# First context quarter requested from ScalarE's queue, and values products in the place of two dummy matmuls

## The chip, the cores and the metric

The kernel runs on all 8 cores of one Trainium2 chip (trn2), on two dies of four cores. Every core runs the same program on its own rows of the batch, and the cores don't talk to each other. The metric is the device time in microseconds of the slowest core. The engines are named PE (TensorE), DVE (VectorE), ACT (ScalarE), POOL (GpSimd) and SP (SyncE).

## The reference

Two layers over x (4 x 256 x 256) with a context of the same shape, cut here to what matters:

```python
x = x + L0_xattn(layernorm(x), ctx, ctx)   # retention-like cross attention, 2 heads of 128
x = x + L0_ffn(layernorm(x))               # 16 experts, top 6, and a shared one
x = x + L1_xattn(layernorm(x), ctx, ctx)   # softmax attention
x = x + L1_ffn(layernorm(x))               # quantised, SwiGLU
# L0_xattn
Q, K, V = (einsum('bshd,hde->bshe', t, Wh) for t in (xh, kh, vh))
scores = einsum('bshe,bthe->bhst', Q, K) / sqrt(hd) * decay
A = maximum(abs(scores.sum(axis=0)), 1)    # summed over the batch
O = einsum('hst,bthe->bshe', A, V)         # then norm, gate relu(x @ wg), product with wo
```

The change lies in L0_xattn alone: K and Q share Wh, so the kernel forms Wh Wh^T once and takes the scores from (x Wh Wh^T) and the raw context.

## The kernel before

Each core holds 32 rows of each of the 4 batch entries (128 tokens, one per partition) and the whole context, transposed: `ctxt[:, h, t]` has channel on the partitions, head h (128 channels) and t = 1024 context rows of the four batch entries. The kernel is written by hand, one instruction list for each engine, and engines meet through semaphores alone. The order within each list is the order of work.

SP issues all input transfers, in this order: x (line 396), Wh (397), the context of head 0 in two pieces of 256 KB, each of two batch entries (400, semaphores `ctxt_in[0]` and `ctxt_in[1]`), the context of head 1 in one piece of 512 KB (401, `ctxt_in[2]`), the constants (402), wo (403), wg (404), then the weights of the experts and of the last layer (412 to 434). It issues without waiting until its twelve buffers of expert weights are full.

PE starts with 8 dummy products (`warm`, line 948: 128 x 128 by 128 x 512, of zeros, in bank 3), turns the centred x (line 956, after DVE's norm of x) and Wh (963), runs one dummy, waits for ACT's copy of the turned Wh (line 836), forms the square of Wh for both heads (968), runs another dummy and waits for `ctxt_in[0]`. Then come two values products of head 0 (`values1`, line 976: context times Wh, 2 matmuls each, shown as 4 records since each matmul of f32 has two), the product Q (985), which waits for ACT's copy of the square (838), two more values products (after `ctxt_in[1]`), and the scores (996): head 0, then head 1 after `ctxt_in[2]`. After two more values products the scores, scaled by DVE (569) and ACT (850), are summed over the batch (1007, with the constants), then the gate (1011, with wg) follows, and the rest of the layer. In the experts PE works without a pause on lines 1067, 1079 and 1089; POOL (470) and ACT (797) split the weights ahead of it, and DVE at line 657 takes maxima of the last layer's weight rows as they land.

ACT's list begins with a wait for POOL's constants and an Exp on a small tile, which brings its function table in (line 834); its next work is the copy of the turned Wh. POOL copies the core's own context columns (line 490) once each head's context has landed: its first copy waits for `ctxt_in[0]` and `ctxt_in[1]`, the second for `ctxt_in[2]`.

Of the kernel before, what the change touches and what calls it, by code (L numbers as in the profile page):

```python
# [23 lines left out]
P = 128  # L24
B, S, D = 4, 256, 256
R = S // CORES
KD = D // P
HD = 128
H1 = D // HD
# [12 lines left out]
RAWS = 12  # L42
GUS = 5
WARM_START = 8
WARM_CST = 1
WARM_COPY = 1
WARM_GN = 1
NATIVE = 1
WARM_SCORES = 5
# [23 lines left out]
def columns(k):  # L73

    return UP if k else FIRST
# [30 lines left out]
def program(nc, x, consts, ctx_t, wh, wg, wo, moe_first, moe_up, moe_down, w1, w2, out):  # L106
    with ExitStack() as stack:
# [3 lines left out]
        def sem(name):  # L111
            return stack.enter_context(nc.semaphore(name))
# [23 lines left out]
        ctxt = arena[:, 0:KD * B * S].rearrange("p (c t) -> p c t", c=KD)  # L136
# [6 lines left out]
        wht_s = arena[:, 5888:6144].rearrange("p (h e) -> p h e", h=H1)  # L143
# [74 lines left out]
        ctxt_in = [sem(f"ctxt_in{i}") for i in range(3)]  # L218
# [18 lines left out]
        wht_copied = sem("wht_copied")  # L237
# [14 lines left out]
        whh_done = sem("whh_done")  # L252
# [88 lines left out]
        WHT_PS, WHH_PS, XT_PS, Q_PS = bank[6][:, 0:H1 * HD], bank[7][:, 0:H1 * HD], bank[4][:, 0:D], bank[5][:, 0:H1 * P]  # L341
# [52 lines left out]
        @block.sync  # L394
        def _(sp):
            sp.dma_start(xres[:], x).then_inc(x_in, 16)
            sp.dma_start(wh_s, wh).then_inc(wh_in, 16)
            for i in range(2):
                t = slice(i * 2 * S, (i + 1) * 2 * S)
                sp.dma_start(ctxt[:, 0, t], ctx_t[0:P, t]).then_inc(ctxt_in[i], 16)  # L400
            sp.dma_start(ctxt[:, 1, :], ctx_t[P:2 * P, :]).then_inc(ctxt_in[2], 16)
            sp.dma_start(cst[:], consts).then_inc(cst_in, 16)
            sp.dma_start(wo_s, wo).then_inc(wo_in, 16)
            sp.dma_start(wg_s, wg).then_inc(wg_in, 16)

            def up_weights(k):
                if k >= RAWS + NATIVE:
                    sp.wait_ge(w_lo, k - RAWS - NATIVE + 1)
                elif k >= RAWS:
                    sp.wait_ge(gu_done, k - RAWS + 1)  # L410
                w = columns(k) * KD
                sp.dma_start(up_raw[:, k % RAWS, 0:w], moe_up[k - 1] if k else moe_first).then_inc(raw_in[k % RAWS], 16)

            def down_weights(i):
                s = slice(i * W2PART, (i + 1) * W2PART)
                sp.dma_start(down_w[:, s, :], moe_down[:, s, :]).then_inc(down_in[i], 16)

            up_weights(0)
            for k in range(1, 8):
                up_weights(k)  # L420
            down_weights(0)
            for k in range(8, 12):
                up_weights(k)
            down_weights(1)
            for k in range(12, 15):
                up_weights(k)
            down_weights(2)
            for k in range(15, UNITS):
                up_weights(k)
            down_weights(3)  # L430
            sp.dma_start(w1n[:, 0:W1_SPLIT, :], w1[:, 0:W1_SPLIT, :]).then_inc(w1_in[0], 16)
            down_weights(4)
            sp.dma_start(w1n[:, W1_SPLIT:, :], w1[:, W1_SPLIT:, :]).then_inc(w1_in[1], 16)
            sp.dma_start(w2n[:], w2).then_inc(w2_in, 16)


            sp.wait_ge(sw_copied, 1)
            sp.dma_start(sw_dram, sw_rows[:]).then_inc(sw_out, 16)
            sp.wait_ge(sw_out, 16)
            sp.dma_start(sw_b[:], sw_dram.rearrange("r p -> (r p)").partition_broadcast(P)).then_inc(sw_in, 16)  # L440

            sp.wait_ge(y_ready, KD)
            sp.dma_start(out[:, P:], o4[:, P:]).then_inc(out_done, 16)
            sp.wait_ge(out_done, 16)
            sp.wait_ge(out_done_act, 16)
# [346 lines left out]
        def _(act):  # L792
# [37 lines left out]

            SCALE_AT = {15: range(0, 2), 16: range(2, 4), 17: range(4, 6)}

            act.wait_ge(consts_ready, 1)
            nc.scalar.activation(table[:], table[:], ACT.Exp)
            act.wait_ge(wht_turned, 1)
# [106 lines left out]
        def _(pe):  # L942
            mm = nc.tensor.matmul

            def warm(n, b):

                for _ in range(n):
                    mm(bank[b][:], zeros_b[:, 0:P], zeros_b[:], start=True, stop=True)  # L948
# [13 lines left out]
            for h in range(H1):  # L962
                last = nc.tensor.transpose(WHT_PS[:, h * HD:(h + 1) * HD], wh_s[:, h, :], ident)
            last.then_inc(wht_turned, 1)
            warm(WARM_CST, 3)
            pe.wait_ge(wht_copied, 1)
            for h in range(H1):
                last = mm(WHH_PS[:, h * HD:(h + 1) * HD], wht_s[:, h, :], wht_s[:, h, :], start=True, stop=True)
            last.then_inc(whh_done, 1)
            warm(WARM_COPY, 3)  # L970

            def values1(h, b, dst, o):

                for s in range(ST):
                    t = b * S + s * P
                    last = mm(dst[:, o + s * HD:o + (s + 1) * HD], ctxt[:, h, t:t + P], wh_s[:, h, :], start=True, stop=True)  # L976
                last.then_inc(v_done, 1)

            pe.wait_ge(ctxt_in[0], 16)
            values1(0, 0, V_PS[0][0], 0)  # L980
            values1(0, 1, V_PS[0][0], ST * HD)
            pe.wait_ge(whh_copied, 1)
            pe.wait_ge(xt_copied, 1)
            for h in range(H1):
                last = mm(Q_PS[:, h * P:(h + 1) * P], whh[:, h, :], xt[:, h, :], start=True, stop=True)
# [6 lines left out]
            for h in range(H1):  # L992
                if h:
                    pe.wait_ge(ctxt_in[2], 16)
                for b in range(B):
                    last = mm(SC_PS[h][b * R:(b + 1) * R, :], qs[:, h, b * R:(b + 1) * R],  # L996
                              ctxt[:, h, b * S:(b + 1) * S], start=True, stop=True)
# [6 lines left out]
            for h in range(H1):  # L1004
                for s in range(ST):
                    o = (h * ST + s) * R
                    last = mm(AT_PS[:, o:o + R], sco[:, h, s * P:(s + 1) * P], fold, start=True, stop=True)
            last.then_inc(folded, 1)
            pe.wait_ge(wg_in, 16)
            for c in range(KD):  # L1010
                last = mm(W_PS, xt[:, c, :], wg_s[:, c, :], start=c == 0, stop=c == KD - 1)
# [6 lines left out]
            for h in range(H1):  # L1018
                pe.wait_ge(v_copied[h], 2 + h)
                for s in range(ST):  # L1020
                    for b in range(B):
                        last = mm(O_PS[b * R:(b + 1) * R, h * HD:(h + 1) * HD], attn[:, h * ST + s, :],  # L1022
                                  val[:, h, b, s, :], start=s == 0, stop=s == ST - 1)
# [5 lines left out]
            for c in range(KD):  # L1029
                last = mm(BETA_PS, wrt[:, c, :], wob[:, c, :], start=c == 0, stop=c == KD - 1)  # L1030
# [7 lines left out]
            for i, cols in enumerate(PROJ_COLS):  # L1038
                for c in range(KD):
                    pe.wait_ge(wyt_copied[c], 1)  # L1040
                    last = mm(PROJ_PS[i], wyt[:, c, :], wog[:, c, cols], start=c == 0, stop=c == KD - 1)
# [65 lines left out]
            for c in range(KD):  # L1107
                last = nc.tensor.transpose(KEYS_PS[:, c * P:(c + 1) * P], ctx_own[:, c, :], ident)
# [47 lines left out]
            for q in range(ST):  # L1156
# [3 lines left out]
                for b in range(B):  # L1160
                    rows = slice(b * R, (b + 1) * R)
                    last = mm(SCORES[b][q], xn[rows, q * P:(q + 1) * P], keys[rows, :], start=True, stop=True)  # L1162
# [24 lines left out]
            for q in range(ST):  # L1187
                pe.wait_ge(prob_ready[1], q + 3)
                for l in range(ST):
                    last = nc.tensor.transpose(LAST_PT[q][:, l * P:(l + 1) * P], prob[:, B - 1, q, l * P:(l + 1) * P], ident)  # L1190
# [4 lines left out]
            for l in range(ST):  # L1195
                for b in range(B):
                    rows = slice(b * R, (b + 1) * R)
                    last = mm(PV_PS[rows, :], vals_t[:, l, rows], prob_t[:, b, l, :], start=False, stop=l == ST - 1)  # L1198
# [13 lines left out]
            for hf in range(2):  # L1212
                for dst, o, done in ((GATE4, 0, gate4_done), (UP4, I4, up4_done)):
                    for c in range(KD):
                        last = mm(dst[hf][:, 0:HALF4], xqt[:, c, :], w1q[:, c, o + hf * HALF4:o + (hf + 1) * HALF4],
                                  start=c == 0, stop=c == KD - 1)
# [3 lines left out]
            for part in range(HPARTS):  # L1220
                pe.wait_ge(hm_ready, part + 1)
                for i in range(2):
                    c = 2 * part + i
                    last = nc.tensor.transpose(HMT_PS[part][:, i * P:(i + 1) * P], hm[:, c * P:(c + 1) * P], ident)
# [4 lines left out]
            for c in range(C4):  # L1229
# [5 lines left out]
                for n in range(KD):  # L1235
                    last = mm(DN_PS[n], hqt[0:rows, c, :], w2q[0:rows, c, n * P:(n + 1) * P], start=False, stop=c == C4 - 1)
# [52 lines left out]
```

## Time and profile before

| | us |
|---|---|
| median of 3 runs | 78.69 (78.66 to 78.78) |
| the profiled execution, whole | 78.41 |
| span of the profiled execution, slowest core (5) | 76.6 |
| spans of all cores | 76.0 to 76.6 |
| busy on the slowest core: PE, DVE, ACT, POOL | 68.9, 42.6, 46.4, 45.9 |

The span runs from the first to the last instruction of one core; the profiled execution's own time is 1.8 us longer. Starts are counted from the span's start. The trace has one line for each instruction or merged group, with the time that its engine sat idle before it and who ended that. The chain of waits follows the work that ended last back to the start.

### The profile page before, as it was taken

To read this page: it belongs to the slowest core of one execution; us is meant where nothing else is said; L and a number is where in the kernel's file an instruction comes from. 1 tells how busy PE (TensorE), PEld (TensorE's weight loads), DVE (VectorE), ACT (ScalarE), POOL (GpSimd) and SP (SyncE) were. 2 spreads that over 40 slices of the span, in tenths; PEclk is the share of its full clock that TensorE was granted. 3 is DMA by queue.
4 is the path that set the end of the run, shared out by engine and by line. 5 is a ranking of instruction groups with operands and counts; after the bars stand their busy time and mean duration, and the time that the engine had idled before them with its cause. 6 is when DMAs were issued, how large, how long until landed. Compare 5 with 4: busy or idle time off the path is not lost.

```text
span 76.6 us, 1418 instructions; the slowest of 8 cores (76.0 to 76.6 us)
## 1 busy us (share of the span) xinstructions
PE 68.9 (90%) x463; PEld 53.3 (70%) x463; DVE 42.6 (56%) x128; ACT 46.4 (61%) x107; POOL 45.9 (60%) x66
## 2 busy tenths in 40 slices
PE   3985999999999999999999999999896969799860
PEld 1353969856599998999999999868643629254540
DVE  1430036366727656333335397997779838587650
ACT  5111363664999994682863123979879999560410
POOL 5130145569899999999999970039566505268000
DMA  0949999999999999999999984000004910000002
GB/s 9 150 159 338 287 320 339 332 309 289 322 300 339 367 316 364 320 310 314 324 324 313 354 295 160 15 0 9 0 4 80 361 72 0 0 0 0 0 9 69
DMA packets 5365, 15.08 MB, mean 197 GB/s; under 512 B 607, under 2 KB 1262, under 8 KB 5358
## 3 DMA queue, kind: packets, MB, share of 16 engines
q1 hardware_dynamic: 5214, 14.92, 60.9%
q8 instruction: 4, 0.07, 0.3%
q10 hardware_dynamic: 144, 0.07, 0.3%
q14 instruction: 3, 0.02, 0.1%
HBM read 14.85 MB, written 0.14 MB: 196 GB/s over the span
## 4 chain that ended last, share of the span: by engine, by line
PE 68%; DVE 11%; DMA 7%; ACT 5%; POOL 3%; issue 2%; SPq 1%; DVEq 0%
PE bank L1067 22%; PE bank L1089 15%; DMA arena<-ctx_t_dram 7%; PE bank L976 5%; PE bank L1079 4%; ACT arena L901 3%; PE bank L1055 2%; PE bank L1102 2%; PE bank L1162 2%; POOL arena L536 2%; PE bank L1198 1%; ACT w1q L803 1%; DVE arena L720 1%; PE bank L1030 1%; PE bank L1022 1%
## 5 line engine op out<-in xcount | busy, mean ns | idle before, releaser
L470 POOL TENSOR_TENSOR up_lo<-up_raw,up_hi 128x704 fp32r<-128x704 f32 x17 | 28.3, 1713 | 1.5 <-ACT up_hi L797 1.5
L797 ACT CAST up_hi<-up_raw 128x704 fp32r<-128x704 f32 x17 | 13.0, 786 | 2.4 <-DMA up_raw<-moe_up_dram 2.3
L1089 PE MATMUL bank<-down_w,hid_t 128*128 128x256 f32 x50 | 13.7, 385 | 0.0
L948 PE MATMUL bank<-zeros_b 128*128 128x512 bf16 x39 | 11.5, 422 | 1.2 <-DVE zeros_b L559 1.2
L643 DVE COPY hid_t<-bank 128x128 f32<-128x128 f32 (+1 forms) x18 | 6.1, 339 | 10.4 <-PE bank L1079 10.4
L1067 PE MATMUL bank<-up_hi,xt_hi 128*128 128x352 f32 x34 | 10.7, 396 | 0.0
L881 ACT ACTIVATE sg<-bank,rstd 128x176 f32<-128x176 f32 x18 | 7.3, 410 | 5.5 <-PE bank L1067 5.5
L1089 PEld LDWEIGHTS bank<-down_w,hid_t 128*128 128x128 f32 x50 | 8.3, 190 | 1.1 <-DVE hid_t L643 0.5
L1067 PE MATMUL bank<-up_hi,xt_lo 128*128 128x352 f32 x34 | 8.3, 324 | 0.0
L1067 PE MATMUL bank<-up_lo,xt_hi 128*128 128x352 f32 x34 | 8.2, 323 | 0.0
L948 PEld LDWEIGHTS bank<-zeros_b 128*128 128x128 bf16 x39 | 4.0, 108 | 5.6 <-issue 2.0
L1067 PEld LDWEIGHTS bank<-up_hi,xt_hi 128*128 128x128 f32 x34 | 6.1, 189 | 0.9 <-POOL up_lo L470 0.2
L635 DVE SCALAR_TENSOR_TENSOR hid<-bank,comb,sg 128x176 f32<-128x176 f32 x16 | 6.3, 393 | 0.8 <-ACT sg L881 0.7
L1067 PEld LDWEIGHTS bank<-up_lo,xt_hi 128*128 128x128 f32 x34 | 5.9, 188 | 0.0
L1067 PEld LDWEIGHTS bank<-up_hi,xt_lo 128*128 128x128 f32 x34 | 5.9, 188 | 0.0
L1079 PE MATMUL bank<-ident,hid 128*128 128x128 f32 x25 | 5.3, 272 | 0.0
L976 PE MATMUL bank<-arena 128*128 128x128 f32 x32 | 4.4, 281 | 0.9 <-DMA arena<-ctx_t_dram 0.9
L976 PEld LDWEIGHTS bank<-arena 128*128 128x128 f32 x32 | 4.0, 191 | 1.8 <-DMA arena<-ctx_t_dram 1.3
L463 POOL TENSOR_TENSOR rstd<-mv,half 128x1 f32<-128x1 f32 x5 | 2.9, 587 | 2.4 <-DVE mv L552 2.4
L901 ACT ACTIVATE arena<-bank,nmx 128x256 f32<-128x256 f32 x8 | 3.7, 478 | 0.6 <-DVE nmx L696 0.6
L1079 PEld LDWEIGHTS bank<-ident,hid 128*128 128x128 f32 x25 | 3.4, 140 | 0.6 <-DVE hid L635 0.2
L569 DVE TENSOR_SCALAR arena<-bank,rstd 128x256 f32<-128x256 f32 x1 | 0.5, 483 | 5.7 <-PE bank L996 5.7
(187 smaller groups left out, 121.4 us busy)
## 6 DMA issues: line engine op xcount, KB each, us to landing
up_raw<-moe_up_dram SPq DMA_DIRECT2D x17, 352.0 KB, 11.3
down_w<-moe_down_dram SPq DMA_DIRECT2D x5, 640.0 KB, 14.8
sw_b<-sw_dram SPq DMA_DIRECT2D x1, 960.0 KB, 5.5
w1n<-w_dram SPq DMA_DIRECT2D x1, 768.0 KB, 16.5
w2n<-w_dram SPq DMA_DIRECT2D x1, 704.0 KB, 20.3
w1n<-w_dram SPq DMA_DIRECT2D x1, 640.0 KB, 19.3
arena<-ctx_t_dram SPq DMA_DIRECT2D x2, 256.0 KB, 5.7
arena<-ctx_t_dram SPq DMA_DIRECT2D x1, 512.0 KB, 7.0
```

The lines of the kernel that those rows point to most:

```text
L463: nc.gpsimd.tensor_tensor(rstd[:, k:k + 1], mv[:, k, 1:2], half[:, 0:1], ALU.pow).then_inc(rstd_ready, 1)
L470: nc.gpsimd.tensor_tensor(up_lo[:, i, :], up_raw[:, k % RAWS, 0:KD * UP], up_hi[:, i, :].bitcast(F32), ALU.subtract).then_inc(w_lo, 1)
L635: nc.vector.scalar_tensor_tensor(out=out_cols, in0=g[:, EI:UP], scalar=share, in1=sg[:, e % 2, :], op0=ALU.mult, op1=ALU.mult).then_inc(hi ...
L643: nc.vector.tensor_copy(hid_t[:, e % HTS, 0:w], HT_PS[e % 2][:, 0:w]).then_inc(hid_copied, 1)
L797: nc.scalar.copy(up_hi[:, (k - NATIVE) % WBUFS, :], up_raw[:, k % RAWS, 0:KD * UP]).then_inc(w_hi, 1)
L881: nc.scalar.activation(sg[:, e % 2, :], GU[e % GUS][:, 0:EI], ACT.Silu, scale=rstd[:, 2:3]).then_inc(silu_done, 1)
L901: nc.scalar.activation(prob[:, b, q, :], SCORES[b][q], ACT.Exp, bias=nmx[:, b, q:q + 1], accum_out=sums[:, b, q:q + 1]).then_inc(exp_done, 1)
L948: mm(bank[b][:], zeros_b[:, 0:P], zeros_b[:], start=True, stop=True)
L976: last = mm(dst[:, o + s * HD:o + (s + 1) * HD], ctxt[:, h, t:t + P], wh_s[:, h, :], start=True, stop=True)
L1067: last = mm(GU[e % GUS][:, 0:UP], a[:, c, :], w[:, (e - NATIVE) % WBUFS, c * UP:(c + 1) * UP], start=k == 0, stop=k == 3 * KD - 1)
L1079: last = nc.tensor.transpose(HT_PS[e % 2][:, o:o + P], hid[:, j * P:(j + 1) * P], ident)
L1089: last = mm(ACC, hid_t[:, e % HTS, o:o + P], down_w[:, j, :], start=False, stop=j == CH - 1)
```

## The change

The first quarter of the context (head 0, batch entries 0 and 1) is requested by ACT as its first instruction, and no longer by SP; SP requests the second quarter with a call of its own. On PE the two dummies around the square of Wh are gone. In place of the first stands the first values product, with the wait for the first quarter ahead of it; the square of Wh and its wait for ACT's copy follow, and then the second values product. Where the values product is defined moves up with it.

```diff
@@ -42,8 +42,6 @@
 RAWS = 12
 GUS = 5
 WARM_START = 8
-WARM_CST = 1
-WARM_COPY = 1
 WARM_GN = 1
 NATIVE = 1
 WARM_SCORES = 5
@@ -395,9 +393,7 @@
         def _(sp):
             sp.dma_start(xres[:], x).then_inc(x_in, 16)
             sp.dma_start(wh_s, wh).then_inc(wh_in, 16)
-            for i in range(2):
-                t = slice(i * 2 * S, (i + 1) * 2 * S)
-                sp.dma_start(ctxt[:, 0, t], ctx_t[0:P, t]).then_inc(ctxt_in[i], 16)
+            sp.dma_start(ctxt[:, 0, 2 * S:], ctx_t[0:P, 2 * S:]).then_inc(ctxt_in[1], 16)
             sp.dma_start(ctxt[:, 1, :], ctx_t[P:2 * P, :]).then_inc(ctxt_in[2], 16)
             sp.dma_start(cst[:], consts).then_inc(cst_in, 16)
             sp.dma_start(wo_s, wo).then_inc(wo_in, 16)
@@ -830,6 +826,7 @@
 
             SCALE_AT = {15: range(0, 2), 16: range(2, 4), 17: range(4, 6)}
 
+            act.dma_start(ctxt[:, 0, 0:2 * S], ctx_t[0:P, 0:2 * S]).then_inc(ctxt_in[0], 16)
             act.wait_ge(consts_ready, 1)
             nc.scalar.activation(table[:], table[:], ACT.Exp)
             act.wait_ge(wht_turned, 1)
@@ -962,22 +959,19 @@
             for h in range(H1):
                 last = nc.tensor.transpose(WHT_PS[:, h * HD:(h + 1) * HD], wh_s[:, h, :], ident)
             last.then_inc(wht_turned, 1)
-            warm(WARM_CST, 3)
+            def values1(h, b, dst, o):
+
+                for s in range(ST):
+                    t = b * S + s * P
+                    last = mm(dst[:, o + s * HD:o + (s + 1) * HD], ctxt[:, h, t:t + P], wh_s[:, h, :], start=True, stop=True)
+                last.then_inc(v_done, 1)
+
+            pe.wait_ge(ctxt_in[0], 16)
+            values1(0, 0, V_PS[0][0], 0)
             pe.wait_ge(wht_copied, 1)
             for h in range(H1):
                 last = mm(WHH_PS[:, h * HD:(h + 1) * HD], wht_s[:, h, :], wht_s[:, h, :], start=True, stop=True)
             last.then_inc(whh_done, 1)
-            warm(WARM_COPY, 3)
-
-            def values1(h, b, dst, o):
-
-                for s in range(ST):
-                    t = b * S + s * P
-                    last = mm(dst[:, o + s * HD:o + (s + 1) * HD], ctxt[:, h, t:t + P], wh_s[:, h, :], start=True, stop=True)
-                last.then_inc(v_done, 1)
-
-            pe.wait_ge(ctxt_in[0], 16)
-            values1(0, 0, V_PS[0][0], 0)
             values1(0, 1, V_PS[0][0], ST * HD)
             pe.wait_ge(whh_copied, 1)
             pe.wait_ge(xt_copied, 1)
```

## Rows read from the trace of the kernel before

**Rows 1.** View of the cores: span and granted TensorE clock.

```profile
core 0: 76.0 us, clock 0.999
...
core 3: 76.4 us, clock 1.000
...
core 5: 76.6 us, clock 1.000
```

**Rows 2.** Chain of waits, core 5: start, length (us), engine and line.

```profile
1.70 5.56 DMA arena<-ctx_t_dram
...
7.30 1.16 PE bank L976 x8
8.46 0.45 PE bank L985 x4
8.91 0.89 PE bank L976 x8
9.80 1.00 PE bank L996 x16
...
11.89 0.81 PE bank L1007 x8
```

**Rows 3.** The same chain on core 0.

```profile
2.65 6.79 DMA arena<-ctx_t_dram
...
9.48 0.64 PE bank L996 x8
...
11.21 0.81 PE bank L1007 x8
```

**Rows 4.** The same chain on core 3.

```profile
1.25 3.60 PE bank L948 x8
...
9.07 1.13 PE bank L996 x16
...
11.28 0.81 PE bank L1007 x8
```

**Rows 5.** Timeline, core 5, POOL's copies of the own context (start, us, operation, [idle before]).

```profile
8.09 0.29 POOL L490 COPY arena<-arena 128x128 f32<-128x128 f32 x1 [3.63 <-DMA arena<-ctx_t_dram]
...
9.68 0.29 POOL L490 COPY arena<-arena 128x128 f32<-128x128 f32 x1 [1.30 <-DMA arena<-ctx_t_dram]
```

**Rows 6.** Timeline, core 5, from the start to the square of Wh.

```profile
0.79 1.28 ACT L834 ACT_TABLE_LOAD   x1 [0.79 <-PEq L1282]
...
0.80 0.38 SPq L396 DMA_DIRECT2D xres<-x_dram  x1
...
1.70 0.89 SPq L400 DMA_DIRECT2D arena<-ctx_t_dram  x2
...
2.64 0.43 SPq L401 DMA_DIRECT2D arena<-ctx_t_dram  x1
...
2.99 0.43 DVE L550 BATCH_NORM_STATS2 bn<-xres 128x6 f32<-128x256 f32 x1 [1.80 <-DMA xres<-x_dram]
...
4.59 0.38 PE L963 MATMUL bank<-ident,arena 128*128 128x128 f32 x2
...
4.81 0.38 PE L948 MATMUL bank<-zeros_b 128*128 128x512 bf16 x1
...
5.01 0.37 ACT L836 COPY arena<-bank 128x256 f32<-128x256 f32 x1 [2.72 <-PE bank L963]
...
5.98 0.38 PE L948 MATMUL bank<-zeros_b 128*128 128x512 bf16 x1
6.18 0.37 ACT L838 COPY arena<-bank 128x256 f32<-128x256 f32 x1 [0.80 <-PE bank L968]
```

**Rows 7.** Windows, core 5: stretch, length, five engines' busy time, PEclk, DMA share, GB/s.

```profile
3.50:4.00 0.50, 0.50 (x3) 0.16 (x2) 0.47 (x3) 0.00 (x0) 0.26 (x1) 1.00 0.00 0
4.00:4.50 0.50, 0.50 (x4) 0.27 (x3) 0.10 (x2) 0.00 (x0) 0.46 (x1) 1.00 0.00 0
```

**Rows 8.** Timeline, core 3, DVE: first reduction of w1's rows.

```profile
44.38 0.96 DVE L657 TENSOR_REDUCE sw_max<-w1n 128x3 f32<-128x768 f32 x1 [0.86 <-DMA w1n<-w_dram]
```

More of the change, by code:

```diff
@@ L964, in _ @@
             last.then_inc(wht_turned, 1)
-            warm(WARM_CST, 3)
[L966 to L969, printed above, removed]
-            warm(WARM_COPY, 3)
             def values1(h, b, dst, o):
@@ L980, in _ @@
             values1(0, 0, V_PS[0][0], 0)
+            pe.wait_ge(wht_copied, 1)
+            for h in range(H1):
+                last = mm(WHH_PS[:, h * HD:(h + 1) * HD], wht_s[:, h, :], wht_s[:, h, :], start=True, stop=True)
+            last.then_inc(whh_done, 1)
             values1(0, 1, V_PS[0][0], ST * HD)
```

## The prediction

> **What bounds the kernel now.** I read four views, in this order. The view of the cores: the slowest core (5) sets the 76.6 us span, core 3 is at 76.4 and core 0 at 76.0 [rows 1]; the clock is granted in full everywhere, so the cores differ by something that happens in their work. The chain of waits, core by core: core 5 does no work on its chain until 7.30, because PE waits for the first quarter of the context, issued at 1.70 and 5.56 us under way [rows 2]. Core 0's chain waits for a different transfer, the second half of the context (channels 128 to 255), issued at 2.65 and landing 6.79 us later at 9.44 [rows 3]. Core 3's chain is PE from its first dummy on, but its L996 block takes 1.13 us where core 5's takes 1.00 [rows 2, 4]: there too the second half of L996 stands for the second context half. After this stretch PE holds the chain through the experts, and the end comes a nearly fixed time after L1007: 76.6 - 11.89 = 64.7 us on core 5, 76.0 - 11.21 = 64.8 on core 0, 76.4 - 11.28 = 65.1 on core 3 [rows 1, 2, 3, 4]. So what the change brings is how much earlier L1007 starts on the slowest core.
>
> Two limits therefore stand one behind the other: the first quarter, felt on core 5, and the second half, which holds L996's second part (head 1) to about 9.5 to 9.7 on every core. On core 5 that half lands just before 9.68, where POOL's copy starts [rows 5]. It is not felt there: PE itself reaches head 1 only half-way through L996, at about 10.2.
>
> **The change, part by part.** Removed: two 512-column dummies. Core 5 has each of them 0.38 us long, at 4.81 and at 5.98, beside the wait for ACT's copies and, the second, ahead of the wait for the context [rows 6]. On core 5 they cost nothing; where PE is never short of data they are worth at most what the first eight take, 3.60 / 8 = 0.45 us each [rows 4].
>
> Added: one DMA issue on ACT. It is not in the trace at that place; SP's issues of the same kind took 0.38 to 0.45 us [rows 6]. If it comes first, the table load (1.28 us from 0.79) moves to about 1.2 to 2.5 and the first Exp behind it to 2.7, and ACT has nothing to do until 5.01 [rows 6]. That is hidden with 2.3 us to spare. Bounds: 0 and, if it all reached the path, 0.45. I take 0, since the nearest row is ACT's idle stretch.
>
> Moved on SP: every issue behind the one that left goes 0.47 us earlier (two issues of L400 in 0.89, L401 at 2.64) [rows 6]. The second quarter goes from 2.17 to about 1.70 and the second half from 2.64 to 2.17; constants, wo, wg and the first expert weights likewise. The bytes are the same, so landings move by anything from 0 to 0.47 us. ACT's request starts about 0.91 us before SP's did (0.79 against 1.70).
>
> The first quarter's landing on core 5, bounded: not earlier at all (7.26), or as long after its issue as now (0.79 + 5.56 = 6.35), or sooner still, 0.79 plus the 2.2 us from issue (0.80) to use (2.99) that x needs, that is 3.0. I take 6.35, from the row of the same transfer. From there on, with the durations of [rows 2], in which eight records of L976 add 0.89 and four 0.45: the old order had behind the quarter two products of values, Q, two more products and head 0 of the scores. The new one has the square of Wh (four records like Q's, 0.45) between the first and the second product, so the chain behind the quarter is 0.45 longer; ACT's copy of the square (0.37 [rows 6]) runs under the second product. PE is then 0.91 - 0.45 = 0.46 us earlier at the end of L996: 10.34 instead of 10.80. The limit behind it: on core 0 the second half lands at 9.44 and L996 ends at 10.12, 0.68 later [rows 3]; on core 5, where it lands at 9.64, that gives 10.32. The two agree, so core 5 gains 0.46 to 0.48 us, and a quarter that lands sooner than 6.3 adds nothing unless the second half moves too. The second quarter has landed by 8.05, when POOL's first copy is released [rows 5], in time for its products, which would start near 8.3.
>
> The other cores: core 0 already stands at this limit, so does core 3 but for the extra dummies. They gain only what the second half gains. So core 5 would end at 76.6 - 0.46 = 76.14, core 0 stays at 76.0, and core 3 at 76.4 becomes the slowest: -0.2 us. To this comes the shift of the SP queue, 0 to 0.47; I take 0.15, since all sixteen DMA engines carry a nearly full load once they run and the same bytes go through them. Sum: 0.2 + 0.15 = 0.35 us. The profiled execution took 78.41 in all, 1.8 more than its span, and the median is 78.69; I take the sum from the median: 78.69 - 0.35 = 78.34.
>
> What is late next: constants for L1007, wo for DVE's sums and wg for L1011 come on the same queue and were no wait on the chain at 11.89 [rows 2]; they would have to be there 0.5 us sooner. And in the experts, core 3's DVE already waited 0.86 us for the first w1 rows (L657) [rows 8]; it has 65.1 us behind L1007 where the others have 64.7 to 64.8, so some 0.35 of that wait is paid. A core that arrives 0.5 us earlier may meet the same limit: this is why I do not count more than 0.35.
>
> A rule of the Trainium skill bears on the moved transfer. In this trace x, issued at 0.80, is in use at 2.99, and between 3.50 and 4.50 core 5's DMA engines move nothing, though the context was asked for at 1.70 [rows 6, 7]. "DMA: Bandwidth & Descriptors", section "Issuing engines are not separate DMA queues", says that transfers issued from SP and ACT run on the same sixteen engines and interleave, and that the second issuer saves issue time alone; its section "Queues, rings and completion order" adds that a completion count waits for all earlier writes of that engine, across queues. By the first, the saving would be the 0.91 us of issue; by the second, x and Wh, which start PE's real work, could land later than now. What that would do here is the last rival.
>
> **The rivals.**
> (a) The whole DMA stream starts earlier. The empty microsecond at 3.5 to 4.5 [rows 7] looks like a latency of the first context packets; begun beside x, it may be hidden, and all later landings come the full 0.47 earlier. For: the hole stands while the whole context is asked for. Against: core 0 has the same landing of the second half as core 5 [rows 3, 5]. Time: 78.69 - 0.2 - 0.47 = 78.0.
> (b) The slowest core hardly gains, because w1 or the second half decides and other bytes take the room. For: core 3's wait [rows 8]. Time: 78.6 to 78.7.
> (c) The quarter lands no earlier than now, or the issue comes behind the table load (0.79 + 1.28 = 2.07, later than SP's 1.70), that is, the change does not do what it says. Then the square of Wh, which ran during the wait, stands behind it and adds its 0.45: core 5 ends at 77.05, time 78.69 + 0.45 = 79.14. It decides once the quarter lands later than 7.26 - 0.45 = 6.81 on core 5; before that the longer chain is paid for. For: half of the way from 6.35 to 7.26 is enough. Against: ACT is free at 0.79, and the table load belongs to the Exp behind the issue.
> (d) x and Wh are delayed by the quarter beside them. If x is caught by the empty microsecond and lands 1.5 us later, the norm, both transposes and all PE work wait. On core 5 the turn of Wh (two records from 4.59, 0.38 us) would end near 6.3 instead of 4.97, which is where the quarter is awaited anyway. Core 3's chain is PE's from 1.25, so it has no such wait to give; it would come to L996's end some 0.4 us late by the same lengths and end at 76.8: 78.69 + 0.2 = 78.9. It decides when x lands over 1.1 us later than now. Against: x is first in its queue. The page's rule named above is what this rival would follow.
>
> **How the numbers follow.** Forecast 0.50, (a) 0.17, (b) 0.20, (c) 0.06, (d) 0.07. Less than 0.2% (0.16 us) either way cannot be told from no change here. Faster: the forecast less 0.01 for its edge, (a), and 0.04 of (b), 0.70. Slower: (c) and (d) less 0.01 for their edge, 0.12. The rest, 0.16 of (b) and the two edges, is no change: 0.18. The forecast's own range is 78.15 to 78.55 (shift of the queue 0.34 down to a loss of 0.06). The stated range goes on to (a)'s 78.0 and just below and to (b)'s end at 78.75: 77.95 to 78.75; (c), (d) and the tail of (a) are left out.
>
> **What would show it.** Right: ACT's issue before its table load at about 0.8; on every core a POOL or PE wait for the second half just before head 1 of L996, at 9.2 to 9.6; L996 starting at or below 9.35 on core 5; L1007 at about 10.9 to 11.2 on all cores, and the spread of the cores' spans down from 0.6 us. Wrong: x in use after 4.0; PE at L976 starting at 7.2 or later with L968 behind it; L1007 earlier on all cores but spans unchanged, which would put the loss in the w1 wait at L657; or records of L976 at more than the 0.11 us each that they take now (eight in 0.89 [rows 2]), because PE idles earlier and its pace drops.

## The result and the profile after

The changed kernel is slower: 79.72 us median of four executions (79.4 to 79.78) against 78.71 us of the kernel before, ratio 1.0099 with the interval 1.0056 to 1.0141. I had forecast 78.34, with 77.95 to 78.75 as the range. The profiled execution took 79.78 us. Ratios, here and below, leave out executions in which a die was disturbed or which lay over 1.5% above the fastest of their kernel; a median given alone counts all. View of the cores (span from first to last instruction, mean granted TensorE clock), changed kernel:

```profile
...
core 3: 78.0 us, clock 1.000
core 4: 77.4 us, clock 0.998
core 5: 76.3 us, clock 1.000
...
```

Core 5, the slowest before, did get shorter (76.6 to 76.3). Core 3 went from 76.4 to 78.0 and sets the time [rows 1]. The other cores lie between 76.2 and 77.4. So a single core sets what the kernel lost. In each of the four executions at least one core spanned 77.6 us or more: core 3 in this one, core 4 in the next (78.0), core 5 in the third (77.6), cores 0, 2 and 6 in the fourth (77.8). The median core of each was at 76.3 to 77.0.

Chain of waits of core 3 (start, length in us, what), changed kernel:

```profile
0.80 3.53 DMA xres<-x_dram
...
5.54 0.66 PE bank L953 x2
6.20 0.43 PE bank L960 x2
6.63 0.85 PE bank L966 x4
7.48 0.85 PE bank L973 x4
8.33 0.85 PE bank L966 x4
9.19 0.85 PE bank L979 x4
10.04 1.14 PE bank L966 x8
...
13.27 0.81 PE bank L1001 x8
```

(L953 and L960 turn x and Wh, L966 are values products, L973 is the square of Wh, L979 is Q, L1001 what L1007 was; L990, the scores, is left out and takes 1.00.) Two things are new against [rows 4], where this core's chain ran through PE from its first dummy. The chain now begins with x, in use at 4.35. And groups of four products take 0.85 us where four took 0.45 [rows 2]: PE runs these at half pace, until about 10.4. L1001 starts at 13.27, L1007 started at 11.28 [rows 4]: 1.99 us late.

Timeline of core 3 up to PE's first useful work (start, us, operation, [idle before and what ended it]), changed kernel:

```profile
0.80 0.38 SPq L394 DMA_DIRECT2D xres<-x_dram  x1
0.80 0.41 ACTq L829 DMA_DIRECT2D arena<-ctx_t_dram  x1
...
1.24 1.28 ACT L831 ACT_TABLE_LOAD   x1 [1.24 <-PEq L1276]
...
1.25 3.59 PE L945 MATMUL bank<-zeros_b 128*128 128x512 bf16 x8 [1.25 <-DVE zeros_b L555]
...
4.35 0.43 DVE L546 BATCH_NORM_STATS2 bn<-xres 128x6 f32<-128x256 f32 x1 [3.16 <-DMA xres<-x_dram]
...
5.54 0.66 PE L953 MATMUL bank<-ident,xne 128*128 128x128 f32 x2 [0.70 <-DVE xne L560]
```

The two requests leave together at 0.80. x is in use 0.79 us later than on this core before (3.56). From x's use to its turn on PE it is 5.54 - 4.35 = 1.19 us of norm, and the eight dummies end at 4.84. So x may be used as late as 3.65 before PE idles. Before, the latest of the eight cores was at 3.56 and the mean at 3.22 (the first L550 record of each core). Now they are at 3.47 to 4.88, mean 4.18. PE idles 0.70 us here, 0.2 to 1.23 on the other cores but core 0.

Not every idle costs the pace. Timeline of PE on core 1, changed kernel:

```profile
1.25 3.60 PE L945 MATMUL bank<-zeros_b 128*128 128x512 bf16 x8 [1.25 <-DVE zeros_b L555]
6.07 0.41 PE L953 MATMUL bank<-ident,xne 128*128 128x128 f32 x2 [1.23 <-DVE xne L560]
```

It idles longest and yet is fast at once (two turns in 0.41 against 0.66), and ends at 76.7. The eighth dummy is still at 0.43 us, the 1.2 GHz level, on nearly every core; a dummy at 2.4 GHz takes 0.22. In the profiles of this study the fast pace came at 3.8 to 7.5 us on cores whose PE had worked all along. Where PE had idled it came as early on some and only at 9 to 10.7 on others.

What separates the two can be read from the trace's own record of the moment at which the full clock was granted. On core 3 this is 10.44, beside a first fast record at 10.46. On core 1 it is 5.57, in the middle of the idle from 4.84 to 6.07. On cores 4 and 6 it falls in the idle too (5.40 and 5.14), on core 7 just ahead of it (4.58). Core 3 is the one core whose idle of this length was over before a grant had come.

The granted-clock column, which reads 1.00 ahead of the first such record as well, does not show this. Windows of core 3 (stretch, length, busy us with the number of records for PE, PEld, DVE, ACT, POOL; PEclk, DMA share, GB/s), changed kernel, then the kernel before:

```profile
7.00:8.00 1.00, 1.00 (x7) 1.00 (x6) 0.00 (x0) 0.04 (x1) 0.29 (x1) 1.00 0.95 311
```

```profile
7.00:8.00 1.00, 1.00 (x12) 1.00 (x10) 0.00 (x0) 0.00 (x0) 0.00 (x0) 1.00 0.99 312
```

PE is busy throughout and PEclk is 1.00 in both, but 7 records stand where 12 stood. The pace has to be read from the records.

A second core lost elsewhere. Core 4, changed kernel: its timeline, DVE at the first reduction of w1's rows.

```profile
45.38 0.95 DVE L653 TENSOR_REDUCE sw_max<-w1n 128x3 f32<-128x768 f32 x1 [1.16 <-DMA w1n<-w_dram]
```

Its L1001 starts at 11.51, only 0.12 after L1007 before (11.39), but 77.4 - 11.51 = 65.9 us follow where [rows 1 to 4] give 64.7 to 65.1; w1's rows are waited for 1.16 us here and on core 7, against 0.86 in [rows 8]. Without core 3 the longest span would still be 77.4, 0.8 us above the 76.6 of before.

### The profile page after: what moved, and what is told of

It is laid out like the page before. It is cut to its first block, busy times and chain, and to the rows that moved or that the text cites. A ratio compares the mean times of both kernels' runs of the same rounds, so it can differ in the third digit from the quotient of the medians.

```text
span 78.0 us, 1414 instructions; the slowest of 8 cores (76.2 to 78.0 us)
## 1 busy us (share of the span) xinstructions
PE 70.8 (91%) x461; PEld 55.4 (71%) x461; DVE 42.6 (55%) x128; ACT 46.2 (59%) x107; POOL 45.9 (59%) x66
## 4 chain that ended last, share of the span: by engine, by line
PE 70%; DVE 12%; ACT 5%; DMA 5%; POOL 3%; issue 2%; DVEq 0%
PE bank L1061 21%; PE bank L1083 15%; PE bank L966 6%; DMA xres<-x_dram 5%; PE bank L1073 4%; ACT arena L898 2%; PE bank L1049 2%; PE bank L1096 2%; PE bank L1156 2%; POOL arena L532 1%; PE bank L1192 1%; ACT w1q L799 1%; DVE arena L716 1%; PE bank L1024 1%; PE bank L1016 1%
## 5 line engine op out<-in xcount | busy, mean ns | idle before, releaser
L945 PE MATMUL bank<-zeros_b 128*128 128x512 bf16 x37 | 11.0, 434 | 1.2 <-DVE zeros_b L555 1.2
L639 DVE COPY hid_t<-bank 128x128 f32<-128x128 f32 (+1 forms) x18 | 6.1, 340 | 10.6 <-PE bank L1073 10.6
L1061 PE MATMUL bank<-up_hi,xt_hi 128*128 128x352 f32 x34 | 10.7, 396 | 0.0
L966 PE MATMUL bank<-arena 128*128 128x128 f32 x32 | 5.7, 327 | 0.0
L966 PEld LDWEIGHTS bank<-arena 128*128 128x128 f32 x32 | 5.3, 243 | 0.5 <-issue 0.4
## 6 DMA issues: line engine op xcount, KB each, us to landing
up_raw<-moe_up_dram SPq DMA_DIRECT2D x17, 352.0 KB, 11.7
```

The lines of the kernel that those rows point to most:

```text
L639: nc.vector.tensor_copy(hid_t[:, e % HTS, 0:w], HT_PS[e % 2][:, 0:w]).then_inc(hid_copied, 1)
L1061: last = mm(GU[e % GUS][:, 0:UP], a[:, c, :], w[:, (e - NATIVE) % WBUFS, c * UP:(c + 1) * UP], start=k == 0, stop=k == 3 * KD - 1)
```

## The experiments

Each was compared with the kernel before on the same chip.

| run | median us | medians behind the ratio: this, before | ratio, 95% interval | PE idle before its fast pace, in the profiled execution |
|---|---|---|---|---|
| changed | 79.72 | 79.72, 78.71 | 1.0099, 1.0056 to 1.0141 | 0.2 to 1.23, one core crawls |
| request alone moved | 80.65 | 80.60, 78.77 | 1.0215, 1.0159 to 1.0271 | 0.61 to 0.93, five crawl |
| order alone | 80.27 | 80.09, 78.77 | 1.014, 0.9992 to 1.0288 | 0.95 to 1.66, two crawl |
| changed, ten dummies | 78.80 | 78.80, 78.77 | 1.0008, 0.9976 to 1.0041 | none (0.40 behind it), none crawls |
| before, six dummies | 80.28 | 79.95, 78.77 | 1.0141, 1.0067 to 1.0215 | 0.59 and 0.69, two crawl |
| request behind the Exp | 80.41 | none | none | 0.81, one crawls |
| Wh on ScalarE's queue, nine dummies | 79.08 | 78.78, 78.98 | 0.9992, 0.9945 to 1.0039 | at most 0.25, none crawls |
| before, ten dummies | 79.07 | 79.07, 78.98 | 1.0033, 1.0002 to 1.0064 | at most 0.25, none crawls |
| request moved, ten dummies | 79.11 | 79.09, 78.98 | 1.0013, 0.9968 to 1.0057 | at most 0.25, none crawls |
| changed, request later, a dummy | 79.07 | 78.77, 78.90 | 0.9947, 0.9892 to 1.0002 | 0.92, one crawls |
| the same, two dummies | 78.89 | 78.89, 78.90 | 0.9992, 0.9953 to 1.0031 | 0.48 (1.09 behind it), none crawls |
| changed again | 80.18 | 79.92, 78.90 | 1.0121, 1.0044 to 1.0198 | 0.35 to 1.21, two crawl |
| order alone, three dummies | 80.39 | 79.52, 79.77 | 0.9979, 0.9914 to 1.0044 | none (0.83 behind it), none crawls |

("Crawls": products at half pace to 9 us or later. Rows 2 to 5 of the table ran on one chip, rows 6 to 9 on a second, rows 10 to 12 on a third, and the last on a fourth, where the kernel before was itself slow.) Single late cores occur in the kernel before as well. With the clock granted in full, none of its 8 executions on the chip of rows 2 to 5 had a core at 77.6 us or more, but 5 of 12 on that of rows 10 to 12. The changed kernel had such a core in all seven of its own. The theory called A in the expectations is: the quarter beside x delays x, PE idles before its turn, and on some cores the fast pace then comes late. What was set against it stands in each expectation.

**The request alone** (old order, both extra dummies):

```diff
-            for i in range(2):
-                sp.dma_start(ctxt[:, 0, t], ctx_t[0:P, t]).then_inc(ctxt_in[i], 16)
+            sp.dma_start(ctxt[:, 0, 2 * S:], ...).then_inc(ctxt_in[1], 16)
...
+            act.dma_start(ctxt[:, 0, 0:2 * S], ...).then_inc(ctxt_in[0], 16)   # ACT's first
```

> The kernel before with the request alone moved: the first context quarter is issued by ACT as its first instruction, PE's list keeps its old order and both dummies. Theory A (x lands about 1 us later because the quarter shares the DMA engines with it, PE stands idle between its eighth dummy and the turn of x, and on some core it then works at half pace for microseconds): 79.4 to 79.9 us, x in use at 3.4 to 4.4, at least one core above 77.2 in every execution. Theory B (the two dummies that are gone let PE's pace drop): 78.2 to 78.7, as both dummies are here. Theory C (the later transfers are disturbed, and w1 comes late in the experts): 79.0 to 79.8, with waits of over 1 us at the first reduction of w1's rows and no half pace.

Measured: 80.65 us, worse than the whole change and above the range that I expected. x is in use at 4.32 in the mean. Chain of core 5, this kernel:

```profile
0.80 3.76 DMA xres<-x_dram
...
8.97 1.66 PE bank L975 x8
...
14.07 0.81 PE bank L1006 x8
```

Eight values products take 1.66 us against 0.89 in [rows 2], and the block that was L1007 starts at 14.07 instead of 11.89. Five of eight cores look like this and span 78.2 to 78.7; the three others end at 76.5, 76.5 and 77.3. The moved request is enough to make the loss.

**The order alone** (changed kernel, both quarters on SP as before):

```diff
-            sp.dma_start(ctxt[:, 0, 2 * S:], ...).then_inc(ctxt_in[1], 16)
+            for i in range(2):
+                sp.dma_start(ctxt[:, 0, t], ctx_t[0:P, t]).then_inc(ctxt_in[i], 16)
...
-            act.dma_start(ctxt[:, 0, 0:2 * S], ...).then_inc(ctxt_in[0], 16)
```

> The kernel before with PE's list of the changed kernel (first values product ahead of the square of Wh, no dummies around it), SP issuing both quarters as before. Theory A: x on time at 2.8 to 3.6, no idle PE before the turn of x, no core with a long half pace; the square of Wh stands behind the context wait, which costs up to 0.45 us on the cores that wait for the quarter and gains up to 0.5 on those that don't: 78.5 to 79.2 us. Theory B: 79.4 to 79.9, as the dummies are gone. Theory C: 78.5 to 78.9.

Measured: 80.27 us, far above the 78.5 to 79.2 of theory A, which had priced the wait but not the pace; theory B, the missing dummies, had come closer. The interval of the ratio, from three executions, still holds 1. x is on time (3.17 in the mean), but PE now stands at the quarter with the square of Wh queued behind it. Chain of core 0, this kernel:

```profile
1.70 5.14 DMA arena<-ctx_t_dram
...
6.88 1.22 PE bank L967 x4
...
13.71 0.81 PE bank L1002 x8
```

PE idled 1.19 us from 5.70 and crawls afterwards. Idle time in another place than before x's turn can bring the half pace too. In the kernel before, the square and the second extra dummy stood in this place. So theory B is right in one point: the dummies that were removed had covered a wait.

**The changed kernel with ten dummies**: `WARM_START = 10` for 8.

> The changed kernel with 10 dummies at the start instead of 8, so that PE has work until about 5.7 us, past the late x. Theory A: PE has no idle time before the turn of x, the half pace ends by 7 us on every core, and the spans of all cores fall to 75.8 to 76.6 save for a w1 wait: 78.2 to 78.7 us. Theory B: 79.2 to 79.8, since the two dummies that were removed stood elsewhere. Theory C: 79.2 to 79.8, with w1 waits.

Measured: 78.80 us, just above the range expected, ratio 1.0008: the loss is gone while x is as late as in the changed kernel (4.29 in the mean). Chain of core 1, this kernel:

```profile
1.25 4.45 PE bank L945 x10
...
6.28 0.45 PE bank L966 x4
...
11.61 0.81 PE bank L1001 x8
```

The norm is done by the time the tenth dummy ends, and the first products take 0.45. Cores 5 and 7 do wait for it, 0.40 and 0.38 us, but behind dummies that were already fast (from 5.06 and 4.63). This is the run that shows that the idle, not the late x as such, makes the loss: two dummies of 0.43 us each, which compute nothing, take the 1% back. All transfers are those of the changed kernel, so late weights alone cannot be what it lost.

**The kernel before with six dummies**: `WARM_START = 6`; x and all transfers as they were.

> The kernel before with 6 dummies at the start instead of 8, transfers untouched: PE ends its dummies near 4.0 us and stands idle until x is normalised (4.1 to 4.6), with x on time. Theory A: the gap alone is enough to bring the long half pace on one or more cores in most executions: 79.2 to 79.9 us. Theories B and C: the same as before, 78.5 to 78.8, because x, the dummies around the square of Wh and all transfers are untouched.

Measured: 80.28 us, ratio 1.0141 (79.95 for the executions behind it; I had expected 79.2 to 79.9). Chain of core 2, this kernel:

```profile
0.80 2.66 DMA xres<-x_dram
...
6.22 1.23 PE bank L968 x4
7.87 1.71 PE bank L976 x8
...
13.15 0.81 PE bank L1007 x8
```

x is on time, PE idled 0.69 us only because it had two dummies fewer, and the same half pace and the same loss come. Together with the run before this one, idle and late x are told apart from both sides.

**The request behind the Exp** (the first of these kernels, with ACT's request moved behind `nc.scalar.activation(table[:], table[:], ACT.Exp)`):

> As e1 (request moved to ACT, PE's old order, both dummies), but ACT issues it behind its table load and first Exp, near 2.7 us. Theory A (idle PE in the first six microseconds brings the half pace, whatever leaves it idle): x is on time again (2.8 to 3.6), no gap ahead of its turn; the quarter lands near 6.5 to 7.8, and the only idle time is the one the kernel before has too, behind the square of Wh: at most one core in eight at half pace past 8 us, 78.6 to 79.3 us. Theory D (a request on ACT's queue costs by itself, whenever it is made): 80 us and more, as e1.

Here my expectation missed. Timeline of core 0, this kernel:

```profile
0.80 1.28 ACT L832 ACT_TABLE_LOAD   x1 [0.80 <-PEq L1281]
...
1.12 0.41 ACTq L833 DMA_DIRECT2D arena<-ctx_t_dram  x1
...
3.25 0.43 DVE L548 BATCH_NORM_STATS2 bn<-xres 128x6 f32<-128x256 f32 x1 [2.06 <-DMA xres<-x_dram]
...
6.08 0.69 PE L962 MATMUL bank<-ident,arena 128*128 128x128 f32 x2 [0.81 <-DMA arena<-wh_dram]
```

I had expected the request at about 2.7, behind table load and Exp. It left at 1.12, while the table load in front of it was running from 0.80 to 2.08. Only 0.32 us later than in the changed kernel, it leaves x alone (3.19 in the mean), but delays Wh: core 0's PE waits for it 0.81 us and crawls to 10.6, 78.8 us; the other seven end at 76.4 to 76.7. The single times were 80.58, 80.24, 81.13 and 78.41; the first three lie over 2% above the last, so no ratio is left. The expected 78.6 to 79.3 was missed, and theory A was wrong in one part: the half pace came from an idle before Wh, which I had not counted.

**Wh on ScalarE's queue, before's order** (`act.dma_start(wh_s, wh)` as ACT's first and gone from SP, `WARM_START = 9`):

> The kernel before with Wh, not the quarter, requested by ACT at the start (half the bytes of the quarter beside x), so that every context piece is requested 0.47 us earlier on SP, and 9 dummies for 8. Theory A: x in use at 3.0 to 3.9, no gap ahead of its turn (nine dummies end near 5.2), fast pace by 6.6 on all cores, second half of the context up to 0.47 earlier: 78.2 to 78.7 us. Theory D: 79.4 or more.

Measured: 79.08 us, ratio 0.9992. That is above the expected 78.2 to 78.7, and the fast pace came as late as 7.2 us where I had said 6.6. Two of the ten executions, at 80.55 and 80.58 us, each with one core at 78.8 or 78.9, are not in the ratio; no profile of them exists. Timeline of core 0, this kernel:

```profile
3.82 0.43 DVE L549 BATCH_NORM_STATS2 bn<-xres 128x6 f32<-128x256 f32 x1 [2.63 <-DMA xres<-x_dram]
```

x is in use at 3.77 in the mean, 0.55 us late, where the quarter with twice the bytes (256 KB against 128) makes it 0.80 to 1.10 late, over the five profiles in which it is requested at the start (4.02 to 4.32 in the mean). The section "Queues, rings and completion order" of the page "DMA: Bandwidth & Descriptors" in the Trainium skill says that each DMA engine takes turns between the queues that have work, packet by packet; two requests begun together would then each go at part of the rate. The trace agrees in this: half the bytes beside x, half to two thirds of the delay.

**Ten dummies without the new order**: the kernel before with `WARM_START = 10`, and the moved request alone with `WARM_START = 10`.

> The kernel before with 10 dummies for 8, nothing else. It tells what e3 owes to its dummies alone. Theory A: PE is busy until 5.7, then turns x and Wh; on the cores that wait for the quarter (1, 5, 6) nothing is lost, on the others up to 0.6: 78.6 to 79.1 us, and L1007 no earlier than in e3. If the moved request and the new order have a gain of their own, e3 (78.8) is 0.2 to 0.5 below this one.

> e1 (request moved, old order, both dummies) with 10 dummies at the start. Theory A: the gap ahead of x's turn is closed, so the 1.6 us that e1 lost against the kernel before come back: 78.6 to 79.2 us. If the request disturbs the start in another way as well, 79.6 or more. Against e3 it tells what the new order of PE and the two dropped dummies are worth when PE is never idle: e3 should be 0.1 to 0.4 faster.

Measured: 79.07 and 79.11 us, ratios 1.0033 and 1.0013. Chain of core 0, the kernel before with ten dummies:

```profile
12.26 0.81 PE bank L1007 x8
```

This block starts at 12.19 in the mean over the cores with ten dummies and at 12.28 when the request is moved too; in the changed kernel with ten, on another chip, at 11.3 to 12.0, mean 11.7. So with PE never idle, the moved request is worth nothing, and the new order is worth 0.5 us at this point. The ratios, 1.0008 against 1.0033, differ by 0.2 us, which their intervals do not separate. Against the kernel before with its own eight dummies (11.21 to 11.89, mean 11.53) that is no gain: the two dummies cost what the order brings.

**Can the order be had without the loss?** The changed kernel with the request behind the Exp and `warm(1, 3)` ahead of `pe.wait_ge(wh_in, 16)`; and the same with `WARM_START = 9`.

> A version that might beat both: the changed kernel with ACT's request behind its first Exp (in e4 the quarter landed at 4.1 to 4.7 all the same, with x on time and Wh late at 4.8 to 6.0), and one dummy between the turn of x and the wait for Wh. PE's new order stays. Theory A: idle PE only where Wh comes after 5.7; half pace past 8 us on about one core in ten, so in every second execution; where it does not happen L1001's products start at 10.9 to 11.4 on all cores: 78.3 to 78.6 us then, 79.5 to 80.5 where one core falls; median 78.5 to 79.5. Theory of the prediction (PE's pace does not matter): 78.3 to 78.5 always.

> As e9 with 9 dummies at the start, so that PE has work until about 6.1 us, past the late Wh. Theory A: no idle PE, no core with a long half pace, the sum products (L1001) start at 11.2 to 11.6: 78.5 to 78.8 us with little scatter, at most 0.2 below the kernel before. Theory of the prediction: 78.6 to 78.9, 0.2 above e9.

Measured: 79.07 us (78.22 to 80.11), ratio 0.9947 with 1 inside its interval; and 78.89 us, 0.9992. The first ratio flatters: it leaves out three of the ten executions, at 79.75, 79.83 and 80.11 us, each with a core at 78.0 or more. In the profiled one of these core 3 crawls. The 78.89 lies just above what theory A gave for the second kernel, in the range of the rival (78.6 to 78.9), so it does not decide between the two. The first has the fastest single times of the study (78.22 us, its cores at 75.5 to 76.5, and 78.36), and is still caught in part of its executions. Timeline of PE on core 3, the first of the two kernels:

```profile
6.72 0.69 PE L961 MATMUL bank<-ident,arena 128*128 128x128 f32 x2 [0.92 <-DMA arena<-wh_dram]
```

The idle has moved to Wh; L1002, the former L1007, starts at 13.64 in this core's chain, and the core ends at 78.3. In the second kernel core 4 waits longer still, in a timeline of PE that reads differently:

```profile
4.88 0.38 PE L953 MATMUL bank<-ident,xne 128*128 128x128 f32 x2
...
6.56 0.44 PE L961 MATMUL bank<-ident,arena 128*128 128x128 f32 x2 [1.09 <-DMA arena<-wh_dram]
```

The turn of x is at the fast pace already (0.38), and an idle of 1.09 us behind it leaves the pace as it is: the turn of Wh takes 0.44. The same holds for core 5 of the kernel before, whose records are fast at 4.59 [rows 6] and still fast behind its wait for the context [rows 2]. Core 6 of the order alone idled longest behind its first fast record (4.13) and kept the pace, eight records in 1.16 us. Its timeline:

```profile
8.73 1.16 PE L967 MATMUL bank<-arena 128*128 128x128 f32 x8 [1.44 <-DMA arena<-ctx_t_dram]
```

It is the idle ahead of the first fast record that endangers the pace.

**The changed kernel again**, unchanged, on another chip:

> The changed kernel itself, on the same chip as these two. Theory A: 79.4 to 80.5 us, at least one core of eight above 77.3 in nearly every execution, and on that core matmul at half pace past 8 us or a wait of over 1 us for w1's rows. If it comes at 78.4 to 78.8 here, the first measurement was an accident of its chip.

Measured: 80.18 us, ratio 1.0121, interval 1.0044 to 1.0198: the loss is there again. Cores 4 and 7 idle 1.21 and 1.14 us and crawl (L1001 at 13.05 and 12.92, spans 77.8 and 77.6). Core 1 is slower yet, 78.7, with L1001 at 11.49. List of its waits (who waits for what: us in total, times, longest):

```profile
ACT up_hi L793 <- DMA up_raw<-moe_up_dram: 6.0, 4, 2.6
...
DVE sw_max L653 <- DMA w1n<-w_dram: 2.2, 1, 2.2
```

Weights came late there, after everything the change touches, and it is this core, not one of the two that crawl, that set the time of this execution. Cores 3 and 5 waited for w1's rows too, 1.27 and 1.83 us. That is the second way of losing, seen on core 4 of the first profile in a smaller size.

**The order alone with three dummies** (the second kernel of this section, with `warm(3, 3)` ahead of `pe.wait_ge(ctxt_in[0], 16)`):

> e2 (PE's new order, SP issues both quarters, x on time) with three dummies between the turn of Wh and the wait for the quarter, where e2's PE stood idle for 0.9 to 1.7 us on the cores that wait for the quarter. Theory A (any idle PE in this stretch brings the long half pace): the dummies end near 7.0, where the quarter is there, no core keeps half pace past 8 us, and of e2's 1.3 us against the kernel before at least 0.8 come back: 78.8 to 79.4 us. If the order itself were the cause, with the square of Wh behind the wait, it stays at 79.8 or more.

Measured: 80.39 us beside 80.24 of the kernel before, ratio 0.9979. The time is not in the expected 78.8 to 79.4 and, taken alone, would speak for the rival; only the comparison on its chip speaks for theory A. Timeline of PE on core 0, this kernel:

```profile
5.52 0.81 PE L946 MATMUL bank<-zeros_b 128*128 128x512 bf16 x3
```

The wait for the quarter is filled, no core is at half pace past 7.3, and the ratio is 0.9979 where that of the order alone was 1.014. Core 4 idled 0.83 us at 6.65, with its fast pace already there, and kept it. On this chip the kernel before was itself slow (a core at 77.6 or more in 7 of 8 executions), and the interval of the order alone held 1, so this is a weaker answer than that of the ten dummies. The trace shows the pace held with dummies in this place; that it is worth 1.4% is not shown.

Over the twelve experiments and the first profile of the changed kernel, 14 cores crawled to 9 us or later. Each had idled 0.59 to 1.21 us before its first fast record. No core without such an idle did. Seven other cores idled as long (0.61 to 1.66 us) ahead of their first fast record and were at the fast pace right after. The trace's records of the grant separate the two groups. On the seven the full clock was granted during the idle or, on one, 0.2 us before it; on the 14 the idle ended without a grant, and the grant came at 9.1 to 10.7. Idle stretches of up to 0.56 us that ended without one did no such harm.

## Why the prediction was wrong

- **What bounds the kernel** was read rightly for core 5 and for core 0: core 5's wait for the first quarter is gone and its chain comes from x through PE, and core 0 still waits for the second half. "The end comes a nearly fixed time after L1007" held on five cores (64.7 on cores 0, 1, 3, 5 and 6); core 3's 78.0 - 13.27 = 64.7 is even shorter than its 65.1, since it comes too late to wait for w1.
- **ACT's issue at nothing**: right. It took 0.41 at 0.80, and the table load ran from 1.24 to 2.52.
- **Quarter landing at 6.35**: too late. It took 3.0 to 4.2 us, landed at 3.8 to 5.0 and was never waited for. That was the lower bound's side (3.0), and it is also the reason for the loss: what the quarter gained, x lost.
- **Landings 0 to 0.47 earlier**: wrong on core 0, where the second half is what is awaited. Chain of core 0, changed kernel:

```profile
2.17 7.63 DMA arena<-ctx_t_dram
...
9.85 0.64 PE bank L990 x8
...
11.58 0.81 PE bank L1001 x8
```

It was asked for 0.48 earlier than in [rows 3] and landed at 9.81 instead of 9.44. The empty microsecond that rival (a) wanted filled was filled. Windows of core 5, changed kernel:

```profile
3.50:4.00 0.50, 0.50 (x3) 0.16 (x2) 0.14 (x1) 0.00 (x0) 0.00 (x0) 1.00 1.02 172
...
```

A DMA share of 1.02 (and 0.72 in the next half microsecond) stands where [rows 7] had 0.00, yet no later landing on core 0 came sooner for it. In the mean of the eight cores the second half landed at 9.32, against 9.36 before: the 0.15 us that I took for the shift of the queue were not there.
- **Core 5 gains 0.46**: it gained 0.29, by the chain of core 5 of the changed kernel:

```profile
6.13 0.80 PE bank L966 x4
...
9.51 1.00 PE bank L990 x16
...
11.60 0.81 PE bank L1001 x8
```

L990 comes 0.29 sooner than L996 in [rows 2]; the first four products, at 0.80 us, are still at half pace.
- **The step that failed** is the first one: "the clock is granted in full everywhere, so the cores differ by something that happens in their work". From it every product had the length it had before. The column reads 1.00 while records take double, so it excluded nothing. The lengths of the records would have told: eight dummies in 3.60 us [rows 4] are 0.45 each, and the later one below takes 0.21. The second thing that failed is a term that the sum did not have: x was left where it was, and came 0.96 us later in the mean (4.18 against 3.22). On seven of eight cores that left PE idle before its turn. On core 3 the 1.99 us come out as follows, beside the chain of core 3 in the kernel before:

```profile
4.84 0.33 PE bank L956 x2
5.17 0.23 PE bank L963 x2
...
5.86 0.71 PE bank L968 x4
6.57 0.21 PE bank L948
```

0.70 idle, + 0.53 for the two turns (1.09 against 0.56), + 1.85 for the products (4 x 0.85 + 1.14 instead of 4 x 0.45 + 0.89), together 3.08; less 1.10 that the change really saves there, for it removes a wait of 0.45 (5.40 to 5.86), a dummy of 0.21 and the square's longer form (0.71 instead of 0.45), and takes 0.18 off L976 and L996. That leaves 1.98. The saving I forecast is inside it, and is outweighed. On the span, 0.35 comes back because w1's rows have arrived by then: 1.6 us. From the slowest core before (76.6) it is 1.4 us, near the 1.37 by which the profiled executions differ (79.78 - 78.41).
- **Rival (d)** had the right mechanism, x delayed by the quarter beside it, with a chance of 0.07 and a price of 0.2 us; the medians differ by 1.0. Its point of decision, 1.1 us later, was a reckoning from core 5, which had a wait to give. On a core without one, x has the time until 3.65, and core 3 used it at 3.56 before: 0.09 us of room. And it priced the delay alone, not what half pace adds.
- **Rival (c)** did not happen, but its place did cost when the order ran without the request (80.27): by the pace, not by the 0.45 us of the square.
- The signs I named as wrong, x in use after 4.0 and records above 0.11 us because PE idles earlier, are what the profile showed: I had written the cause down and given it no price.

What stays open: why weights come late on single cores (65.9 us behind L1001 on core 4; core 1 of the repeat), and whether the change makes that likelier. It happens in other kernels of this study too, and no run isolates it. Nor is it shown what sets the moment of the grant, which scatters from 4.0 to 7.3 us on cores with no idle ahead of it; so whether an idle ends before it cannot be foretold. No version beats the kernel before beyond its interval.

## What to carry to other kernels

Before a transfer is put beside the first one, work out how late that first one may land: here the eight dummies' end less the norm's 1.19 us, a room of 0.09 us on the tightest core. Dummies ahead of the first fast record are not waiting time to be tidied up but cover; removing or shortening it cost about 2 us on each core that was caught, and since the slowest of eight cores counts, 1 to 2% of the kernel. Read the pace from the records of the slowest core, not from the clock column, and judge a start-up change over several executions.

## What the runs showed of the hardware

- The granted-clock column reads 1.00 ahead of the first recorded grant, while four products take 0.85 us instead of 0.45 (0.43 against 0.22 us for a 512-column dummy, 1.2 and 2.4 GHz).
- Where an idle of 0.59 to 1.21 us was over before the full clock had been granted, PE stayed at 1.2 GHz until 9.1 to 10.7 us (14 cores of 14). Where the grant fell into the idle or before it, up to 1.66 us did nothing to the pace. Which core is caught changes from one execution to the next.
- A 256 KB request started in the same instant on a second queue made x 0.80 to 1.10 us late (3.22 before, 4.02 to 4.32 in the mean), one of 128 KB 0.55. Started 0.32 us later, the 256 KB left x nearly as it was (3.19 to 3.35 in the mean of three profiles, though 4.55 on one core) and delayed Wh, which was in use as late as 6.72.
- A DMA request that stands in ScalarE's list behind a table load and an Exp left at 1.12 us, while the table load ran from 0.80 to 2.08.
